# Perceiver block: where the cross-attention's contexts, norm and last keys, and the self-attention's transposes, stand in the order of work

**Profiler page.** The page is one execution under the profiler, slowest core; times in us unless marked ns, Lnnn a source line. Parts: engine busy times, 40 slices in busy tenths (PEclk is TensorE's granted clock), DMA queues, the critical chain, the costliest instruction groups (busy, mean ns, idle before and its releaser), DMA issues. The chain is left out here.

```text
span 1138.3 us, 26320 instructions
## 1 busy us (share of the span) xinstructions
PE 1095.7 (96%) x9129; PEld 879.6 (77%) x9129; DVE 828.0 (73%) x1969; ACT 567.5 (50%) x1606; POOL 635.4 (56%) x985
## 2 busy tenths in 40 slices
PE   6989899999999999999988899999999999999998
PEld 5867577777777777777656688888888888799998
DVE  5767477777777777767764988787787789666674
ACT  3435344544454454444543676676666767622221
POOL 0257477666667766666774755555545546522221
PEclk8999899999999999999988999999999999999999
DMA  8303121211212121121421100000000000000000
GB/s 327 135 29 92 50 59 43 59 46 45 59 46 59 43 59 45 45 59 45 133 72 73 78 1 1 1 1 1 1 2 2 1 2 1 2 11 10 18 18 20
DMA packets 28511, 51.16 MB, mean 45 GB/s; under 512 B 3432, under 2 KB 17384, under 8 KB 26728
## 3 DMA queue, kind: packets, MB, share of 16 engines
q1 hardware_dynamic: 28392, 49.61, 13.9%
HBM read 46.45 MB, written 3.15 MB: 44 GB/s over the span
## 5 line engine op out<-in xcount | busy, mean ns | idle before, releaser
L957 PE MATMUL ps<-rounded 128*128 128x256 f32 (+1 forms) x1376 | 414.2, 301 | 3.0 <-ACT words L916 1.6
L959 PE MATMUL ps<-rounded 128*128 128x256 f32 (+1 forms) x1376 | 391.5, 285 | 0.0
L958 PE MATMUL ps<-rounded 128*128 128x256 f32 (+1 forms) x1376 | 391.4, 284 | 0.0
L957 PEld LDWEIGHTS ps<-rounded 128*128 128x128 f32 x1376 | 260.1, 189 | 71.1 <-issue 67.6
L959 PEld LDWEIGHTS ps<-rounded 128*128 128x128 f32 x1376 | 261.1, 190 | 1.4
L958 PEld LDWEIGHTS ps<-rounded 128*128 128x128 f32 x1376 | 260.9, 190 | 1.3
L616 POOL TENSOR_TENSOR words<-words 128x256 f32<-128x256 f32 (+1 forms) x128 | 128.6, 1005 | 171.9 <-DVE words L1404 171.0
L788 ACT ACTIVATE words<-ps,words 128x257 f32<-128x257 f32 x256 | 119.4, 472 | 175.0 <-DVE words L1385 169.6
L892 ACT COPY words<-ps 32x256 f32<-32x256 f32 x256 | 93.0, 363 | 53.3 <-PE ps L1181 51.0
L794 ACT COPY words<-ps 128x512 f32<-128x512 f32 x128 | 74.9, 585 | 68.6 <-PE ps L1027 67.1
L1399 DVE TENSOR_TENSOR words<-ps,words 128x256 f32<-128x256 f32 (+1 forms) x128 | 70.9, 554 | 49.9 <-PE ps L959 49.9
(11 more groups left out here) (125 smaller groups left out, 2017.2 us busy)
## 6 DMA issues: line engine op xcount, KB each, us to landing
words<-in_kvT SPq DMA_DIRECT2D x64, 257.0 KB, 2.6
words<-in_pairs SPq DMA_DIRECT2D x8, 1024.0 KB, 6.3
words<-in_kvn SPq DMA_DIRECT2D x64, 128.0 KB, 2.3
words<-in_x SPq DMA_DIRECT2D x2, 1024.0 KB, 9.7
words<-in_qS SPq DMA_DIRECT2D x1, 2048.0 KB, 8.2
words<-in_gu SPq DMA_DIRECT2D x2, 1024.0 KB, 9.2
words<-in_oS SPq DMA_DIRECT2D x1, 2048.0 KB, 7.8
out<-words SPq DMA_DIRECT2D x8, 256.0 KB, 2.1
```

The lines of the kernel that those rows point to most:

```text
L957: nc.tensor.matmul(o, wh, xh, start=first and j == 0, stop=False)
L958: nc.tensor.matmul(o, wh, xl, start=False, stop=False)
L959: ins = nc.tensor.matmul(o, wl, xh, start=False, stop=last and j == n - 1)
```

**Starting point.**

- median of three runs: 1140.52 us
- profiled execution, its span: 1140.06 us, 1138.3 us
- busy TensorE, VectorE, ScalarE, GpSimd: 96%, 73%, 50%, 56%
- mean granted TensorE clock: 0.987 of 2.4 GHz
- cross-attention, 200 to 540 us: context product on VectorE (L1380), mean: 283 ns, x82
- same stretch: rope product (L1404) on VectorE, rope sum (L616) on GpSimd, mean: 550 ns, 1009 ns
- self-attention, 660 to 940 us: waits of TensorE: none listed

**Task.**

```python
x = x + xattn(layernorm(x), ctx_512, Wq, w_kc_q, w_kc_kv, W_qr, W_kr, Wo)
x = x + attn(layernorm(x), q_w, kr_w, down_w, upk_w, upv_w, o_w)
x = x + ffn(layernorm(x), w_gate, w_up, w_down)

# xattn, 16 heads:
q_big = rope(einsum(hidden_q @ Wq.T, w_kc_q));  q_r = einsum(q_big, W_qr)
kv_r = rope(kv_c);                              k_r = einsum(kv_r, W_kr)
attn = softmax(einsum(q_r, k_r))                # 257 keys
ctx_c = einsum(attn, kv_r);  ctx_lat = einsum(ctx_c, w_kc_kv);  out = ctx_lat @ Wo.T
# attn: causal, 32 heads, 8 key heads, rope on 16 + 16 of 64 dims;  ffn: (silu(gate) * up) @ w_down.T
```

**Change tried.** In the cross-attention, VectorE makes two contexts in each odd step (that of the step before at its beginning, its own before the last rope product, or, where there are no queries, after the reciprocals) and none in even steps. The norm takes two slots in each of the steps 3 to 7; its last step is an activation of ScalarE at p = 0 of the next tile, and its transposes stand at p = 1 (the last tile keeps three slots and p = 7). The last key is loaded, roped and transposed at the beginning, and its four products with the output weights stand in the query units before tile 0 instead of in tile 0; the stores follow them, while the place of the read-back in SyncE's queue stays as it was. In the self-attention the transposes of the weights come before the scores.

```diff
+            sp.dma_start(klraw[0:64], a["kvn"][:, 0, LC]).then_inc(ld_l, 16)
+            sp.dma_start(klcos[0:64], a["ncos"][0:1, LC].to_broadcast([64, P])).then_inc(ld_l, 16)
             sp.dma_start(XCOS, a["xcos"]).then_inc(ld_tab, 16)
...
+            for k in range(3):
+                save_last(k)
             sp.wait_ge(fold_done, 4 * (XP - 1))
...
             for m in range(4, 60):
-                if m in (6, 7, 8, 9):
-                    save_last(m - 6)
+                if m == 5:
+                    save_last(3)
                 load_keys(m, m % 2)
                 load_rows(m - 1, (m - 1) % 2)
                 if m == 9:
...
@@ TensorE, cross-attention
                 if p == 2 and has_prev:
                     pe.wait_ge(cx_evac, 8 * t)
+                    if t > 1:
+                        pe.wait_ge(lnT_evac, t + NT - 1)
...
-                if is_tile(t, 0) and i:
-
-                    pe.wait_ge(q_ready, p // 2 + 8)
-                    if p == 1:
-                        pe.wait_ge(klT_evac, 1)
-                    nc.tensor.matmul(LK, klT, W2[:, p - 1:p + 1].rearrange("p r d -> p (r d)"), start=True,
+                if isinstance(t, int) and t < 0 and p % 4 == 3:
+
+                    j = 4 * (t + 2) + p // 2
+                    pe.wait_ge(q_ready, j)
+                    nc.tensor.matmul(LK, klT, W2[:, j - 1:j + 1].rearrange("p r d -> p (r d)"), start=True,
                                      stop=True).then_inc(g_done, 1)
-                if p == 7 and has_a and has_prev:
-                    pe.wait_ge(q_ready, 4 * t + 11 if not isinstance(t, int) else min(64, 4 * t + 11))
-                    ln_transposes(t + NT, 0, 6)
+                if has_a and (is_tile(t, NT - 1) and p == 7 or p == 1 and t > 1):
+                    pe.wait_ge(q_ready, min(64, 4 * t + p // 2 + 8))
+                    ln_transposes(t + NT if p == 7 else t + NT - 1, 0, 6)
...
@@ ScalarE, cross-attention
+                if has_a and isinstance(t, int) and (is_tile(t, NT - 1) and p == 7 or p == 0 and t > 1):
+
+                    k = t - 1 if p else t - 2
+                    act.wait_ge(lnT_done, NT + k)
+                    wait_alone(act, ln_bias, k + 1, act_tick)
+                    nc.scalar.activation(hn[:, 0], xres[:, k], ACT.Identity, bias=nbias, scale=rstd[:, 0]).then_inc(hn_ready, 1)
...
@@ VectorE, cross-attention
+                def context(m, t, p, tp, i):
+
+                    dve.wait_ge(av_done, m - 1)
...
+                    dve.wait_ge(rb_evac, m - 1)
+                    nc.vector.tensor_tensor(dst, CX.rearrange("p (g s) -> p g s", g=4),
+                                            rsp[:, i].rearrange("p (g s) -> p g s", g=4), ALU.mult).then_inc(cx_evac, 1)
...
+                if i and ((p >= 3 and has_a) or (p < 3 and has_prev)):
+
+                    context(n - 1, t, p - 1, tp, 0)
...
+                odd_values = i and ((p >= 2 and has_a) or (p < 2 and has_prev))
+                if odd_values and has_q:
+                    context(n, t, p, tp, 1)
                 if has_q:
                     nc.vector.tensor_tensor(r2v[64:128], q[0:64], sin[64:128], ALU.mult).then_inc(rope_mul, 1)
                 norm(1)
                 if has_a and p:
                     reciprocals()
+                if odd_values and not has_q:
+                    context(n, t, p, tp, 1)
...
@@ TensorE, self-attention
+                if alive(r, 3, cur, prev):
+
+                    pe.wait_ge(sweights_ready, n - 2)
+                    at_least(pe, bd_act, n - 3)
+                    for e in range(2):
+                        last = nc.tensor.transpose(TRS[:, e * P:(e + 1) * P], sm[:, 1 - g, e * P:(e + 1) * P], ident)
+                    last.then_inc(strans_done, 1)
                 if alive(r, 2, cur, prev):
...
-                if alive(r, 3, cur, prev):
...
```

More of the change, by code:

```diff
@@ L147, in perceiver @@
         ae = carve(P)
-        top[0] += 8
+        nbias = carve(1)
+        top[0] += 7
         raw0 = top[0]
@@ L181, in perceiver @@
         kvn = carve(BT, LC, 64)
-        klT = carve(P)
         KT = place(ARENA + 6144, BT, L)
@@ L190, in perceiver @@
         klcos = place(ARENA + 14096, P)
+        klT = klraw
         WQS = place(a0, KD, SG, 2 * P)
@@ L220, in perceiver @@
         bd = carve(2, 4, BT * 64)
-        gs = place(top[0] - 1024, 2, 2 * D)
+        gs = place(top[0] - 2048, 4, 2 * D)
         GH = [rplace(hnT0 + NTOK // 2, HC * P), rplace(hnT0 + NTOK + NTOK // 2, HC * P),
@@ L246, in perceiver @@
         LK = ps[:, 6, :]
-        LKT = ps[:, 7, 256:256 + 64]
+        LKT = ps[:, 1, 0:64]
         AX_ = ps[:, 7, 256:256 + 32]
@@ L283, in perceiver @@
         ln_step = sem("ln_step")
+        ln_bias = sem("ln_bias")
         hn_ready = sem("hn_ready")
@@ L353, in perceiver @@
         ld_g = [sem("ld_g0"), sem("ld_g1")]
-        g_saved = [sem("g_saved0"), sem("g_saved1")]
+        g_saved = sem("g_saved")
         consts = sem("consts")
@@ L491, in _ @@
                     sp.dma_start(rkrw, a["krw"]).then_inc(ld_k, 16)
-            sp.dma_start(klraw[0:64], a["kvn"][:, 0, LC]).then_inc(ld_l, 16)
-            sp.dma_start(klcos[0:64], a["ncos"][0:1, LC].to_broadcast([64, P])).then_inc(ld_l, 16)
             sp.dma_start(SCOS, a["scos"]).then_inc(ld_s2, 16)
@@ L497, in _, with save_last @@
             sp.dma_start(EVEN, a["even"]).then_inc(ld_s2, 16)
+            def save_last(k):
+                sp.wait_ge(g_evac, k + 1)
+                sp.dma_start(glast.rearrange("t (b e r) d -> e (t b) r d", b=BT, e=2)[:, :, 2 * k:2 * k + 2],
+                             gs[:, k].rearrange("p (r d) -> p r d", r=2)).then_inc(g_saved, 16)
+            for k in range(3):
+                save_last(k)
             sp.wait_ge(fold_done, 4 * (XP - 1))
@@ L511, in _ @@
                 load_rows(m, m)
[L513 to L516, removed]
             def load_last(t):
                 if t == 0:
-                    sp.wait_ge(g_saved[0], 32)
-                    sp.wait_ge(g_saved[1], 32)
+                    sp.wait_ge(g_saved, 64)
                 if t > 1:
@@ L659, in step @@
                     split_lo(0, 0)
-            split_x_lo(0, 0)
-            pre_units(step, 0, XP - 1)
             pool.wait_ge(ld_l, 32)
@@ L669, in _ @@
             last.then_inc(kl_ready, 1)
+            pool.wait_ge(kl_ready, 1)
+            nc.gpsimd.memset(klT, 0.0).then_inc(klT_zero, 1)
+            split_x_lo(0, 0)
+            pre_units(step, 0, XP - 1)
             pool.wait_ge(fold_done, 4 * (XP - 1))
@@ L799, in step @@
                     nc.scalar.copy(rsp[:, i], RB).then_inc(rb_evac, 1)
-                if is_tile(t, 0) and i:
[L802 to L805, removed]
-                if p == 7 and has_a and has_prev:
-                    lnT_out(t + NT, t - 1, 6)
+                if isinstance(t, int) and t < 0 and p % 4 == 3:
+                    k = 2 * t + 4 + p // 4
+                    act.wait_ge(g_done, k + 1)
+                    nc.scalar.copy(gs[:, k], LK).then_inc(g_evac, 1)
+                if has_a and isinstance(t, int) and (is_tile(t, NT - 1) and p == 7 or p == 0 and t > 1):
[4 more added lines that the diff above has]
+                if has_a and (is_tile(t, NT - 1) and p == 7 or p == 1 and t > 1):
+                    lnT_out(t + NT if p == 7 else t + NT - 1, t - 1 if p == 7 else t - 2, 6)
                 if has_a and tp % 2 and p == 3 and not is_tile(t, NT - 1) and not is_tile(t, NT - 3):
@@ L830, in _ @@
                     lnT_out(2 * p, 2 * p - 1, 7)
+                if p == 1:
+                    act.wait_ge(klT_done, 1)
+                    act.wait_ge(klT_zero, 1)
+                    for e in range(2):
+                        half = slice(64 * e, 64 * e + 64)
+                        last = nc.scalar.copy(klT[half, half], LKT[half])
+                    last.then_inc(klT_evac, 1)
                 if p in (1, 2):
@@ L853, in _ @@
                 k += 1
[L854 to L859, removed]
             x_tiles(act, step)
@@ L1050, in step @@
                     last.then_inc(av_done, 1)
-                if is_tile(t, 0) and i:
-                    pe.wait_ge(q_ready, p // 2 + 8)
-                    if p == 1:
-                        pe.wait_ge(klT_evac, 1)
-                    nc.tensor.matmul(LK, klT, W2[:, p - 1:p + 1].rearrange("p r d -> p (r d)"), start=True,
+                if isinstance(t, int) and t < 0 and p % 4 == 3:
+                    j = 4 * (t + 2) + p // 2
+                    pe.wait_ge(q_ready, j)
+                    nc.tensor.matmul(LK, klT, W2[:, j - 1:j + 1].rearrange("p r d -> p (r d)"), start=True,
                                      stop=True).then_inc(g_done, 1)
-                if p == 7 and has_a and has_prev:
-                    pe.wait_ge(q_ready, 4 * t + 11 if not isinstance(t, int) else min(64, 4 * t + 11))
-                    ln_transposes(t + NT, 0, 6)
+                if has_a and (is_tile(t, NT - 1) and p == 7 or p == 1 and t > 1):
```

(42 more changed lines are left out.)

**Effect.** Change in run time: +0.4%.

The kernel after takes 1144.08 us (median; 1143.25 to 1146.36) against 1140.51 us before: a ratio of 1.004, 95% interval 1.003 to 1.0049. It is slower by about 3.6 us, inside the range that was given and on the side that was given 35%. Its profiled execution is one of the longer ones, 1146.36 us with a span of 1144.6 us.

The account below looks back on a forecast made before the run. TensorE was taken to bound the cross-attention, so only its waits count: gains of about 6 us against 6 to 8 us lost to late rope products, plus 0.6 us in the first tile, nearly cancel; 1141 us, range 1133 to 1149 us.

Parts of the forecast that it names:

- the side that was given 35%: Whole kernel: the outcome that it gets slower, chance 0.35, against faster 0.34 and within 0.2% 0.31.
- the late rope product: Cross-attention, odd steps: a context before the last rope product delays it about 0.35 us; 6 to 8 us lost over 14 tiles.
- the strongest way to the other side: Cross-attention: late rope sums stall all three pairs of a tile by 0.4 us, giving 1148 us; no separate chance.
- the last context ahead of the output product: Cross-attention: contexts of a tile are complete one step earlier, so most of TensorE's 2.9 us wait goes.
- the order of two small products in the self-attention: Steady self-attention: nothing waits there, so transposes ahead of scores were claimed neutral, with no gain or loss.
- the 2.2 us from the last keys: Ahead of a query transposition's 2.8 us wait: GpSimd's four operations leave (about -1.3 us), one product may fall in (about -0.9 us).
- the wait of 4.3 us for the read-back: TensorE's wait for the last-keys rows: stays 4.3 us, as the read-back remains behind key and value loads in SyncE's queue.
- 1.5 us less at the tail and the start of the self-attention: Cross-attention's tail and self-attention's start: gains there counted together as -1.5 us.

**Why the prediction was right, and where it was wrong.**

The forecast was 1141 us, with gains and losses that nearly cancel and a loss from a late rope product; 1144.08 us was measured, a ratio of 1.004 (1.003 to 1.0049).

**The main cause.** The kernel is slower because VectorE, in each odd step of the cross-attention, makes that step's own context ahead of the last rope product. That context has to wait for TensorE's values and ScalarE's copy of the same step, so the rope product starts about 0.4 us later, and with it GpSimd's sum (1.27 us) and TensorE's query transposition, which stands in line for it. In the kernel after, the transposition's weight loads waited 11.6 us for GpSimd in 30 places between 200 and 540 us; before there was no such wait. With only this context moved behind the rope product the kernel took 1128.18 us instead of 1144.08 us: steps 0, 4 and 6 of a tile fell from 3.91 us to 3.55 us each, and tiles 2 to 13 from 402.8 us to 389.8 us. With the cross-attention's part of the change alone the kernel took 1144.88 us, 1.0047 of before.

**Right in its mechanism, wrong in its slack: the late rope product.** The forecast took the 0.17 us between the end of GpSimd's sum and the transposition's weight load for slack, and so expected some 0.2 us lost in up to three of four pairs of steps, 6 to 8 us in all. Lost were 0.36 us in each of three, 13.0 us in tiles 2 to 13. What it had named as the strongest way to the other side, three stalls of 0.4 us, is what the 30 waits show. The slack was there only because TensorE was late itself. In steps 4 and 6 of the kernel before, a transposition ahead of the values waited for VectorE's last context: its weight load came 0.11 to 0.12 us after that context in every one of tiles 2 to 13, behind an idle stretch of about 0.12 us in step 4 (0.48 us once) and 0.23 us in step 6. Ahead of step 0, the norm's transposes made step 7 of the tile 0.36 us longer, and the load came 0.4 us after the sum. The change ends both, as contexts are made earlier and those transposes stand at step 1, and with them goes the slack: with the context moved behind the rope product the load follows the sum by 0.05 to 0.07 us in all three steps.

**The gains in the cross-attention were undersized by as much.** Of the listed waits for the last context ahead of the output product 2.9 us were counted. Against the kernel before, step 2, with that product, became 4.5 us shorter in the twelve tiles, and steps 4 and 6 without their wait for the context, which the list of TensorE's waits does not show, another 4.2 us. With the context moved behind the rope product these gains stand alone: 389.8 us for tiles 2 to 13, 8.7 us less than the 398.5 us before. The kernel after has both: 13.0 - 8.7 = 4.3 us more, 402.8 us. That the time came out close to 1141 us is therefore in part luck: loss and gain here were each some 6 us larger than forecast.

**Wrong: that the order of two small products in the self-attention is neutral.** The transposes ahead of the scores alone gave 1136.5 us, 0.997 of before (0.9955 to 0.9985). The forecast looked for waits, found none, and took the products' own time as fixed. But the block of scores, transposes and values took 1.91 us instead of 2.20 us when nothing waited, and 1.88 us with the transposes behind the values; in both orders weights 64 and 128 columns wide alternate less. New waits of the transposes (11.7 us in the kernel after) gave most of it back.

**Wrong: the 2.2 us from the last keys.** GpSimd's four operations and one product were expected to fall out of a wait of 2.8 us ahead of a query transposition. The wait stayed at 2.8 us, and the last keys' part alone took 1139.7 us, 1.0003 of before. That the wait of 4.3 us for the read-back stays was right: 4.1 us with this part alone, 5.2 us in the kernel after.

**Wrong: 1.5 us less at the tail and the start of the self-attention.** The stretch from tile 14 to the first mask of the self-attention went from 72.9 to 74.9 us, with the cross-attention's part alone to 73.3 us. TensorE's granted clock differs in these three traces (0.91, 0.93 and 0.95 there), and at like clock the part costs more: 72.2 us with the last keys alone against 74.9 us with all (both 0.93), and 70.8 us with the self-attention's transposes put behind the values against 73.3 us with the cross-attention's part (both 0.95). So about 2.6 us were lost here instead of 1.5 us gained. TensorE's wait for ScalarE's copy ahead of the transposes of the weights grew from 4.8 to 7.3 us; whether that is all of it was not tried.

**What stays open.** The three parts alone multiply to 1.0047 x 0.997 x 1.0003 = 1.0020, the whole is 1.004; each has an interval of about 0.0015 to either side, so up to 2 us may be an effect of the parts together, or none. In the profiled execution of the kernel after TensorE's granted clock was lower at the beginning; the stretch from 20 to 40 us (busy time per engine with instructions, then granted clock, DMA share and GB/s; kernel before first) shows 0.72 where the kernel before had 0.85. Over the first 80 us it was 0.91, also with the context moved behind the rope product, and 0.94 to 0.96 in the kernel before and with each part alone; the first scores came at 88.2 us, with the last keys alone at 86.1 us. Why was not tried.

```profile
20.00:40.00 20.00, 18.14 (x130) 15.94 (x128) 15.18 (x45) 8.21 (x20) 4.15 (x5) 0.85 0.61 226
20.00:40.00 20.00, 18.40 (x109) 15.56 (x109) 14.00 (x44) 7.24 (x18) 4.01 (x4) 0.72 0.61 234
```

**What to carry to other kernels.**

Before an operation is put ahead of another on an engine, follow the one that is pushed back to its last consumer and compare the delay with the slack there: 0.4 us of an engine that was busy for 73% of the span cost 1.1 us in each of twelve tiles, because it stood in a chain of three engines. Ask too what makes the slack: most of the 0.17 us here came from another wait, which the same change removed. A saving on the bounding engine is worth only what the next wait leaves: 0.3 us in each of 62 blocks, 18.6 us, could be had in two orders of the self-attention, of which one kept about 3 us and the other lost more than all. And a list of TensorE's waits can be empty while it loses time: compare the lengths of steps with a run that lacks the cause, and look at the waits of its weight loads.

**What was not expected of the hardware.**

The same matmuls take 2.20 or 1.91 us by their order alone, and 1.88 us in a third order. What the two short orders share is two changes between weights of 64 and 128 columns instead of four; if that is the cause, two changes cost about 0.3 us, and one about 0.15 us by this estimate. The Trainium skill says, in "TensorEngine Tiling (Array Packing)", section "Key Properties", that a change of the tiling mode, not of the tile alone, drains TensorE. The trace fits that, with its 0.15 us, if weights of 64 and of 128 columns run in different modes; no row here shows the mode or the drain itself.

A wait of TensorE of 0.38 us for GpSimd was listed under the weight load and hardly showed in the matmuls' rows, whose ends are modelled: by them the values' matmuls in that place end at 345.48 us and the next one starts at 345.62 us, 0.14 us later, while their weights had been loaded since 345.24 us. So the waits of the matmuls understate what TensorE loses in gaps of a few tenths of a microsecond.
